# Silu on ScalarE for three of four row groups, and new orders of the work on every engine

## The diff under test

For row groups 1 to 3 ScalarE applies Silu to the gate bank, and VectorE makes one product of the result with the up bank; group 0 keeps the tanh and its two passes. The first Silu waits for all exponentials. A gate bank of those groups is handed back when Silu has read it. All lists are written anew: the same other steps, on the same engines (GpSimd's and VectorE's shares of the quantization are as before, as are the fillers at the start), in another order, from the first head pair on; the filler transposes of the end go from 83 to 47, and the store of group 1 is issued ahead of that of group 0. The diff, with the lists cut to their ends:

```diff
--- before.py
+++ after.py
@@ -39,6 +39,7 @@
 
     LATE = (14, 15)
     PE_TURNED = ((14, 15), (15,), (15,))
+    SILU_FROM = 1
     FULL, EARLY = slice(0, 10), slice(4, 10)
 
...
                         pe.wait_ge(wt_taken, 3)
                 k = 2 * fu + j
-                nc.tensor.matmul(take_bank("gate", k, gate_taken, k + 1)[:, 0:NI], xqT[:, j, :], wgT[:, :], start=True,
+                nc.tensor.matmul(take_bank("gate", k, tanh_done if fu >= SILU_FROM else gate_taken, k + 1)[:, 0:NI], xqT[:, j, :], wgT[:, :], start=True,
                                  stop=True).then_inc(gate_done, 1)
                 nc.tensor.matmul(take_bank("up", k, h_done, k + 1)[:, 0:NI], xqT[:, j, :], wuT[:, :], start=True,
...
-            warm(20); x_turn(0); warm(7); biases(); project(0, 1); project(0, 0); project(1, 1); project(1, 0)
...
-            scores(14, 0); scores(15, 0); values(12); xq_turn(0); oproj(11); gate_up(0, 0); gate_up(0, 1); values(13)
-            oproj(12); turn_on_pe(15, 1, 1); turn_on_pe(15, 1, 0); oproj(13); turn_on_pe(15, 2, 1)
-            turn_on_pe(15, 2, 0); turn_on_pe(14, 0, 1); values(14); values(15); oproj(14); oproj(15); xq_turn(1)
-            turn_on_pe(14, 0, 0); turn_on_pe(15, 0, 0); turn_on_pe(15, 0, 1); gate_up(1, 0); values_late(14)
-            values_late(15); oproj_late(14); oproj_late(15); gate_up(1, 1); hq_turn(0); xq_turn(2); warm_end(5)
-            gate_up(2, 0); gate_up(2, 1); warm_end(30); xq_turn(3); warm_end(7); gate_up(3, 0); gate_up(3, 1); down(0)
-            hq_turn(1); warm_end(5); warm_end(26); down(1); hq_turn(2); down(2); hq_turn(3); down(3); warm_end(5)
-            warm_end(5)
+            warm(20); x_turn(0); warm(7); biases(); project(0, 0); project(1, 0); project(0, 1); project(1, 1)
...
+            scores(15, 1); scores(14, 0); scores(15, 0); values(12); xq_turn(0); oproj(11); oproj(12); gate_up(0, 0)
+            turn_on_pe(15, 1, 0); gate_up(0, 1); values(13); turn_on_pe(15, 1, 1); turn_on_pe(15, 2, 0)
+            turn_on_pe(15, 2, 1); oproj(13); turn_on_pe(14, 0, 1); values(14); values(15); oproj(14); oproj(15)
+            turn_on_pe(14, 0, 0); turn_on_pe(15, 0, 0); turn_on_pe(15, 0, 1); xq_turn(1); values_late(14)
+            values_late(15); oproj_late(14); oproj_late(15); gate_up(1, 0); gate_up(1, 1); warm_end(2); xq_turn(2)
+            warm_end(3); gate_up(2, 0); gate_up(2, 1); warm_end(28); xq_turn(3); hq_turn(0); gate_up(3, 0)
+            gate_up(3, 1); hq_turn(1); down(0); down(1); warm_end(10); hq_turn(2); down(2); warm_end(4); hq_turn(3)
+            down(3)
...
-            moves(9); moves(10); moves(11); moves(12); moves(13); moves(14); store(0); store(1); store(2); store(3)
+            moves(9); moves(10); moves(11); moves(12); moves(13); moves(14); store(1); store(0); store(2); store(3)
...
-            normalise(15, 0); hq_unit(0); hq_sign(0); xq_set(1); hq_set(0); f_root(2); xq_sign(2); xq_unit(2)
-            xq_set(2); f_root(3); xq_sign(3); xq_unit(3); xq_set(3); hq_set(1); hq_unit(2)
...
+            move(14, 2); xq_set(1); normalise(14, 0); hq_sign(0); hq_unit(0); normalise(15, 0); hq_set(0); f_root(2)
+            xq_sign(2); xq_unit(2); xq_set(2); f_root(3); xq_sign(3); xq_unit(3); xq_set(3); hq_set(1); hq_unit(2)
...
 
+            def silu(fu, j):
+
+                k = 2 * fu + j
+                if k == 2 * SILU_FROM:
+                    for c in range(3):
+                        act.wait_ge(exp_done[c], 2 * PAIRS)
+                act.wait_ge(gate_done, k + 1)
+                if k > 1:
+                    act.wait_ge(h_done, k - 1)
+                nc.scalar.activation(th[:, j, :], bank_at["gate", k][:, 0:NI], ACT.Silu).then_inc(tanh_done, 1)
...
-            normalise(15, 2); take_turned(15, 1, 0); take_turned(15, 1, 1); take_turned(15, 2, 1)
-            take_turned(15, 2, 0); take_z(14); take_z(15); take_turned(14, 0, 1); take_xq(1); take_turned(14, 0, 0)
-            take_turned(15, 0, 0); tanh(1, 0); take_turned(15, 0, 1); take_z_late(14); take_z_late(15); tanh(1, 1)
-            take_xq(2); take_hq(0); tanh(2, 0); tanh(2, 1); take_xq(3); tanh(3, 0); tanh(3, 1); output(0); take_hq(1)
-            take_hq(2); output(1); take_hq(3); output(2); output(3)
...
+            exp(15, 1, 1); take_z(12); take_xq(0); exp(14, 0, 0); exp(14, 0, 1); exp(15, 0, 0); tanh(0, 0)
+            tanh(0, 1); normalise(15, 2); take_z(13); take_turned(15, 1, 0); take_turned(15, 1, 1)
+            take_turned(15, 2, 1); exp(15, 0, 1); take_turned(15, 2, 0); take_z(14); take_turned(14, 0, 1)
+            take_z(15); take_turned(14, 0, 0); take_turned(15, 0, 0); take_turned(15, 0, 1); take_xq(1)
+            take_z_late(14); take_z_late(15); silu(1, 0); silu(1, 1); take_xq(2); silu(2, 0); silu(2, 1); take_xq(3)
+            silu(3, 0); silu(3, 1); take_hq(0); take_hq(1); output(0); output(1); take_hq(2); output(2); take_hq(3)
+            output(3)
...
 
+            def swiglu(fu, j):
+
+                k = 2 * fu + j
+                if fu > 1:
+                    dve.wait_ge(hq_steps[fu - 2], UNIT)
+                dve.wait_ge(tanh_done, k + 1)
+                dve.wait_ge(up_done, k + 1)
+                nc.vector.tensor_tensor(hh[:, fu % 2, NI * j:NI * j + NI], th[:, j, :], bank_at["up", k][:, 0:NI],
+                                        ALU.mult).then_inc(h_done, 1)
...
-            invert(15, 1); swiglu1(0, 0); xq_up(1); swiglu2(0, 0); swiglu1(0, 1); swiglu2(0, 1); hq_max(0)
-            hq_scale(0); invert(14, 0); invert(15, 0); hq_inv(0); hq_grid(0); xq_down(1); hq_up(0); hq_down(0)
...
+            invert(14, 0); xq_sign(1); xq_grid(1); xq_up(1); xq_down(1); swiglu1(0, 0); swiglu1(0, 1); swiglu2(0, 0)
+            swiglu2(0, 1); hq_max(0); hq_scale(0); hq_inv(0); invert(15, 0); hq_grid(0); hq_up(0); hq_down(0)
             residual(1); f_stats1(2); f_stats2(2); f_var(2); f_norm(2); xq_max(2); xq_scale(2); xq_inv(2)
-            swiglu1(1, 0); swiglu2(1, 0); xq_grid(2); xq_up(2); residual_late(); xq_down(2); f_stats1(3)
-            swiglu1(1, 1); f_stats2(3); swiglu2(1, 1); f_var(3); hq_max(1); f_norm(3); hq_scale(1); xq_max(3)
-            xq_scale(3); hq_inv(1); xq_inv(3); swiglu1(2, 0); swiglu1(2, 1); xq_grid(3); swiglu2(2, 0); xq_up(3)
-            swiglu2(2, 1); xq_down(3); hq_max(2); hq_unit(1); hq_sign(2); hq_grid(1); hq_sign(1); hq_up(1)
-            hq_scale(2); hq_down(1); hq_inv(2); swiglu1(3, 0); swiglu1(3, 1); swiglu2(3, 0); swiglu2(3, 1); hq_max(3)
-            hq_grid(2); hq_scale(3); hq_up(2); hq_inv(3); hq_down(2); hq_unit(3); hq_set(2); hq_grid(3); hq_up(3)
-            hq_sign(3); hq_down(3); hq_set(3)
+            residual_late(); f_stats1(3); xq_grid(2); xq_up(2); f_stats2(3); xq_down(2); f_var(3); swiglu(1, 0)
+            swiglu(1, 1); hq_max(1); f_norm(3); hq_sign(1); xq_max(3); hq_scale(1); xq_scale(3); xq_inv(3); hq_inv(1)
+            swiglu(2, 0); xq_grid(3); swiglu(2, 1); xq_up(3); hq_unit(1); xq_down(3); hq_grid(1); hq_max(2); hq_up(1)
+            hq_down(1); hq_scale(2); hq_sign(2); swiglu(3, 0); hq_inv(2); swiglu(3, 1); hq_max(3); hq_grid(2)
+            hq_scale(3); hq_up(2); hq_inv(3); hq_down(2); hq_unit(3); hq_set(2); hq_grid(3); hq_up(3); hq_sign(3)
+            hq_down(3); hq_set(3)
 
 
 # ---- launch: eight cores, each with its own share of the batches and all the weights ----
```

More of the change, by code:

```diff
@@ new lines, in _ @@
+            scores(0, 1); scores(0, 2); scores(0, 0); vproj(0); vproj(1); scores(1, 0); scores(1, 2); x_turn(1)
+            vproj(2); project(2, 1); project(2, 0); project(3, 0); scores(1, 1); vproj(3); scores(2, 1); scores(2, 0)
+            vproj(4); project(3, 1); vproj(5); vproj(6); vproj(7); scores(2, 2); project(4, 1); scores(3, 2)
+            scores(3, 0); scores(3, 1); project(4, 0); project(5, 0); project(5, 1); values(0); vproj(8)
+            scores(4, 2); scores(4, 0); scores(4, 1); project(6, 0); oproj(0); project(6, 1); vproj(9); vproj(10)
@@ new lines, in _ @@
+            scores(5, 0); values(1); scores(5, 2); scores(6, 2); scores(5, 1); values(2); scores(6, 0); scores(6, 1)
+            oproj(1); oproj(2); vproj(11); project(7, 0); project(8, 0); project(7, 1); project(8, 1); values(3)
+            scores(7, 1); scores(7, 0); scores(7, 2); oproj(3); vproj(12); vproj(13); values(4); scores(8, 1)
+            scores(8, 0); scores(8, 2); project(9, 1); project(9, 0); project(10, 0); values(5); scores(9, 1)
+            scores(9, 0); scores(9, 2); project(10, 1); project(11, 1); oproj(4); oproj(5); project(11, 0)
@@ new lines, in _ @@
+            scores(10, 0); scores(10, 1); scores(10, 2); values(6); values(7); scores(11, 0); scores(11, 1); oproj(6)
+            oproj(7); project(12, 1); project(12, 0); vproj(14); vproj(15); scores(11, 2); scores(12, 2); values(8)
+            scores(12, 1); scores(12, 0); project(13, 1); project(13, 0); project(14, 1); values(9); scores(13, 1)
+            scores(13, 0); scores(13, 2); project(15, 1); oproj(8); project(14, 0); values(10); scores(14, 2)
```

(77 more changed lines are left out.)

93 lines of the change are left out of this document (2 added, 91 removed).

## The program it belongs to

```python
def attn(x, Qs, Qbs, Ks, Kbs, Vs, Vbs, O, Ob):
    q = einsum('bpd,hdk->bphk', x, Qs) + Qbs      # k and v alike
    scores = einsum('bqhk,bKhk->bhqK', q, k) / sqrt(64)
    attn = softmax(where(causal, -100000., scores))
    z = einsum('bKhk,bhqK->bqhk', v, attn)
    return einsum('bqhk,hkd->bqd', z, O) + Ob

def ffn(x, w_gate, w_up, w_down):                 # I = 352, H = 128
    gate, y = fp4_linear(x, w_gate), fp4_linear(x, w_up)
    return fp4_linear(silu(gate) * y, w_down)

x = x + attn(layernorm(x), ...)                   # x: (16, 512, 128) f32
x = x + ffn(layernorm(x), ...)
```

## The kernel as it stood

| | before |
|---|---|
| median of 3 runs | 184.32 us (183.95 to 185.71) |
| profiled execution, span of the slowest core (core 5) | 181.7 us |
| spans of the 8 cores | 178.6 to 181.7 us |
| busy: PE | 172.5 us (95%) |
| busy: DVE | 155.2 us (85%) |
| busy: ACT | 140.6 us (77%) |
| busy: POOL | 121.2 us (67%) |
| mean granted TensorE clock, core 5 | 0.991 |

### One profiled run, no edit

The page is one execution under the profiler, slowest core; times in us unless marked ns, Lnnn a source line. Parts: engine busy times, 40 slices in busy tenths (PEclk is TensorE's granted clock), DMA queues, the critical chain, the costliest instruction groups (busy, mean ns, idle before and its releaser), DMA issues.

```text
span 181.7 us, 4393 instructions; the slowest of 8 cores (178.6 to 181.7 us)
## 1 busy us (share of the span) xinstructions
PE 172.5 (95%) x1148; PEld 119.2 (66%) x1148; DVE 155.2 (85%) x496; ACT 140.6 (77%) x402; POOL 121.2 (67%) x219
## 2 busy tenths in 40 slices
PE   4859999999999999999999999999999999999984
PEld 4635566555656766557558565666576888789964
DVE  0575899999999989999999999999996469999930
ACT  2086999999989999999999999969978563413050
POOL 3202353959899999898997999969899953316000
PEclk9996999999999999999999999999999999999999
DMA  5966300656845868574747677666764100000012
GB/s 127 203 142 145 98 5 0 179 164 170 227 133 127 219 181 236 130 205 120 206 107 205 189 212 191 186 154 170 220 187 110 32 0 2 0 4 19 10 29 61
DMA packets 21000, 23.20 MB, mean 128 GB/s; under 512 B 10360, under 2 KB 15056, under 8 KB 20976
## 3 DMA queue, kind: packets, MB, share of 16 engines
q1 hardware_dynamic: 15216, 14.82, 30.9%
q0 software_dynamic: 2880, 7.18, 14.8%
q10 hardware_dynamic: 2880, 0.92, 2.2%
HBM read 3.24 MB, written 0.52 MB: 21 GB/s over the span
## 4 chain that ended last, share of the span: by engine, by line
PE 48%; issue 12%; DVE 9%; POOL 5%; ACT 2%; DVEq 1%; POOLq 0%; ACTq 0%
PE bank L359 9%; PE bank L325 9%; PE bank L475 5%; PE bank L301 5%; DVE sc L875 4%; PE bank L461 3%; POOL sc L586 3%; PE bank L428 3%; PE bank L430 3%; POOL pT L219 2%; PE bank L280 2%; DVE w_in L898 2%; PE bank L335 2%; PE bank L282 2%; PE bank L281 2%
## 5 line engine op out<-in xcount | busy, mean ns | idle before, releaser
L666 ACT ACTIVATE sc<-sc,negmax 128x384 f32<-128x384 f32 (+3 forms) x128 | 70.3, 556 | 1.4 <-DVE negmax L875 1.3
L586 POOL TENSOR_SCALAR sc<-sc,rinv 128x384 f32<-128x384 f32 (+1 forms) x96 | 51.1, 546 | 9.6 <-DVE rinv L885 8.7
L875 DVE CUSTOM_DVE_ANT_0 sc<-bank,mask 128x384 f32<-128x384 f32 (+3 forms) x128 | 55.6, 478 | 1.9 <-PE bank L325 1.8
L325 PE MATMUL bank<-k_sb,q_sb 64*128 64x128 f32 (+3 forms) x256 | 41.4, 452 | 0.2 <-DVE negmax L875 0.2
L359 PE MATMUL bank<-pT,v 128*64 128x384 f32 (+2 forms) x248 | 35.4, 406 | 0.0
L325 PEld LDWEIGHTS bank<-k_sb,q_sb 64*128 64x128 f32 x256 | 21.6, 188 | 14.9 <-issue 9.7
L219 POOL DMA_DIRECT2D pT<-squares x48 | 24.7, 518 | 4.5 <-issue 2.5
L219 POOL DMA_DIRECT2D pT<-w_in x42 | 21.7, 519 | 5.0 <-DVE w_in L898 2.9
L666 ACT ACTIVATION_READ_ACCUMULATOR sc<-sc,negmax 128x1 f32 x128 | 24.8, 194 | 0.0
L359 PEld LDWEIGHTS bank<-pT,v 128*64 128x64 f32 x248 | 15.9, 136 | 13.4 <-issue 10.5
L898 DVE STREAM_TRANSPOSE squares<-sc 128x1024 f32<-128x1024 f32 (+1 forms) x23 | 23.4, 1042 | 1.2 <-POOL sc L586 0.4
(11 more groups left out here) (129 smaller groups left out, 294.2 us busy)
## 6 DMA issues: line engine op xcount, KB each, us to landing
pT<-squares SPq DMA_DIRECT2D x70, 80.0 KB, 2.6
pT<-w_in SPq DMA_DIRECT2D x70, 80.0 KB, 2.4
pT<-squares POOLq DMA_DIRECT2D x42, 80.0 KB, 2.6
pT<-w_in POOLq DMA_DIRECT2D x42, 80.0 KB, 2.5
w_in<-in_L_attn_Ks SPq DMA_DIRECT2D x2, 256.0 KB, 7.6
wo_sb<-in_L_attn_O SPq DMA_DIRECT2D x1, 512.0 KB, 6.7
out_x<-y_out SPq DMA_DIRECT2D x4, 128.0 KB, 2.0
pT<-squares SPq DMA_DIRECT2D x10, 48.0 KB, 2.1
```

Source lines behind the costliest of these rows:

```text
L325: last = nc.tensor.matmul(to[a][:, at:at + m], q_sb[rows, hs % 2, P * i:P * i + P], k_sb[rows, hs % 2, 0:m], start=True, stop=True)
L586: last = nc.gpsimd.tensor_scalar(p, p, rinv[:, h % 2, a, i:i + 1], 1.0, ALU.mult, ALU.mult)
L666: last = nc.scalar.activation(p, p, ACT.Exp, scale=-1.0, bias=negmax[:, he % 2, a, i:i + 1], accum_out=rsum[:, he % 2, a, i:i + 1])
L875: last = nc.vector.tensor_tensor_reduce(out=sc[:, h % 2, a, AT[i]:AT[i] + m], in0=bank_at[f"S{c}{a}", h][:, at:at + m], in1=mask[:, SEQ - ...
```

## Timing with the edit

Faster: a run takes 1.3% less time than it did.

| | before | after |
|---|---|---|
| median of 4 runs each, same chip | 184.14 us (183.95 to 185.71) | 182.15 us (181.41 to 182.69) |
| ratio, 95% interval | | 0.987 (0.983 to 0.992) |
| profiled execution, span of the slowest core | 181.7 us (core 5) | 179.6 us (core 3) |
| busy: PE / DVE / ACT / POOL | 172.5 / 155.2 / 140.6 / 121.2 us | 167.4 / 152.9 / 141.9 / 121.7 us |

On one chip in every execution, and on others in some, half of the chip or two of its cores show a mean granted clock of 0.84 to 0.96 and spans of 184 to 202 us whatever the kernel; such halves are left out of every comparison here.

A forecast was written before the change was run, and what follows sets the result against it. The prediction took TensorE to be full through attention and VectorE to be the limit after it. It summed 184.3 - 2.7 (gate passes) - 0.3 (fillers) + 0.5 (table load) = 181.8 us, range 179.7 to 184.0.

The forecast's parts named there:

- What the end was to give: After attention: 2.7 us from six gate passes and 0.3 us from fewer fillers, less 0.5 us for a table load.
- Six gate passes off VectorE are 2.7 us off the end: After attention, VectorE taken as the limit: six passes go at 0.445 us each, 2.7 us less.
- 0.5 us for the table load: Before the first Silu: ScalarE's 1.28 us function table load, beside TensorE's output and gate products, charged at 0.5 us.
- Fewer fillers before the last turns give back 0.3 us: At the end: ten filler transposes in place of 31, up to 0.8 us back, 0.3 us counted.
- Nothing for the new order of attention: Attention stages: TensorE busy without a gap and no work removed, so zero gain, uncertain by about 1.5 us either way.
- The way to the other side: New lists delay attention some 3 us, low clock doubles the last two down products: 187 us; slower by over 1%: 0.16.

The follow-up runs named there:

- new first steps: Lists of before with only the first steps reordered: query weights split and projected before the key weights, no Silu; ratio to before 1.000 (0.996 to 1.004).

## Afterwards

### Why the prediction was right, and where it was not

The prediction said 181.8 us; 182.15 us was measured (0.987 of before, interval 0.983 to 0.992). The total was close by luck: the terms of the sum were wrong in opposite directions. What the end was to give (2.5 us net) gave 0.3 to 0.5, and attention, which was to give nothing, gave 1.6 us on the slowest core.

**Main cause.** Silu for the last row groups and the new orders help only together, and the larger part of the gain is not at Silu but in the cores that meet a low clock near their start. Before, the slowest core was one of them in 21 of 22 executions; their mean span went from 181.0 to 179.9 us, that of the others from 179.1 to 178.7 us. The slowest core's span fell by 2.1 us: 0.5 us of that behind the residual sum of the second batch, 1.6 us ahead of it, before any Silu is applied.

That the parts help only together is shown for the end: from that residual sum to VectorE's last pass it took 27.1 us before, 26.5 with the whole change, 27.8 with Silu alone on the old lists and 28.6 with the new lists alone and tanh kept. With either part alone the spans of the four cores compared rose on average as well, by 1.6 and 1.8 us. The whole change was measured again on another chip at 0.986.

**Six gate passes off VectorE are 2.7 us off the end: the step that failed.** The passes did go, but VectorE's busy time in the end stage fell by 2.16 us only, from 25.84 to 23.68 us; two such passes take 0.89 us and the next one starts 0.80 us after the first of them, so 0.445 us for each was somewhat high. Of these 2.16 us only 0.60 reached the stage, which went from 27.13 to 26.53 us, because idle time rose from 1.29 to 2.85 us. The price of a pass was carried over to the path, on the ground that VectorE is busy for the whole of a 5 us window there; TensorE was busy for the whole of it too. The passes had filled latencies of other engines:

- 0.51 us of wait for the first Silu. Its table load of 1.28 us began only when the gate product was done, although ScalarE stood idle before. With a Silu of one column in an earlier idle gap, which brings the load forward, the stage took 26.1 us in place of 26.5.
- twice 0.33 us for the up products of group 3. They come at the end of a chain through four engines: VectorE's rounding of that group's input ended at 158.95 us, then GpSimd scaled it, TensorE turned it, ScalarE copied it, TensorE multiplied. With an unrelated turn of TensorE moved out of that chain the stage still took 26.5 us, since that turn had stood beside ScalarE's copy.
- 0.29 us for the output product of the last two head pairs, which is added late. This wait stands with the new lists and tanh as well, so it comes from the new order.

**0.5 us for the table load: right** in its size, 0.43 us by the run with the load brought forward. It was not hidden beside the gate products, as the prediction had it: it began only when the gate product was done.

**Fewer fillers before the last turns give back 0.3 us: wrong in its sign.** From VectorE's last pass to the end it took 7.3 us in place of 7.0 on the median core. The fillers before the turn of group 2 went from 31 to 10, but that turn still started 0.9 us after VectorE had its input ready (169.09 and 170.00 us), and the turn of group 3 came 1.20 us after VectorE's last pass, 0.84 before. Without those last 14 fillers the end after VectorE's last pass fell from 7.3 to 6.4 us. With Silu alone and the old counts of 30 and 31 fillers, TensorE ran without a gap and set the end itself, so the cut of the fillers looks like a condition for the gain from Silu rather than an addition to it; this is read from that trace, and fewer fillers on the old lists were not tried.

**Nothing for the new order of attention: wrong.** From the first projection to the second residual sum the slowest core took 135.61 us before and 134.39 after. Silu begins behind that sum, so this is not Silu's. Behind it is a stretch of 3.4 us, on a few cores twice that, between 9 and 17 us into the span, in which the granted clock of many cores is at its lower level. Over all executions a core whose mean clock was under 0.995, which is a core with such a stretch, took 181.0 us before and 179.9 us after; the others went only from 179.1 to 178.7 us. Before, TensorE had no wait of more than 0.2 us from the projections to 100 us on the slowest core, which had the stretch, so what was lost stayed: over the kept profiles with the old lists such cores were 1.55 us behind the others at VectorE's 13th row maximum as at the 7th, and 1.35 us behind at the second residual sum. In the kernel after TensorE waits near 20 us for VectorE's row maxima anyway; the timeline of core 5 (full clock), then of core 3 (with the low stretch):

```profile
20.40 0.66 PE L411 MATMUL bank<-ident,xn 128*128 128x128 f32 x4 [1.14 <-DVE negmax L888]
```

```profile
21.99 0.66 PE L411 MATMUL bank<-ident,xn 128*128 128x128 f32 x4 [0.45 <-DVE negmax L888]
```

The low stretch partly disappears in that wait: with the new lists such cores are 1.73 us behind at the 7th row maximum, 0.93 at the 13th and 0.66 at the residual sum. That the lists of attention shrink the loss is thus shown in traces of several kernels, but on six cores only that had one stretch under the new lists; no run changed the steps near 20 us alone, so that this wait is the cause stays a reading. The new first steps are at most a small part: with the old ones put back into the changed kernel the ratio to before was 0.987 (0.983 to 0.992), against 0.986 with the new ones, and with the new ones alone on the old lists it was 1.000 (0.996 to 1.004). They go with fewer low-clock cores (27% on the old lists, against 51% for before on the same chip), but that alone did not move the slowest core.

**The way to the other side** had the clock falling to its lower level in the waits of the end. In the changed kernel the end stage shows a clock of 1.00, and the last products took 1.58 us as before; it did not come. It did on one core of eight with the new lists and tanh, where TensorE waited for 2.02 us just ahead of the fall; the other cores had the same wait there and kept the clock.

### What to carry to other kernels

When passes are taken off the busiest engine, walk its list behind each of them and ask what the next instruction waits for: here only 0.6 of 2.2 us reached the end. An order tuned to the old load, fillers above all, has to be changed with it, or the saving becomes idle time, as it did with Silu alone. And where the time is that of the slowest of many cores, find what makes that core slow: a change that hides its disturbance can be worth more than one that shortens every core.

### What the runs showed of the hardware

- A table load is executed where it stands in ScalarE's order, behind the wait of the activation that needs it: it began at 150.89 us, when the gate product ended, after 1.31 us of idle time. The Trainium skill, "ScalarE: Activation LUTs", section "Step-by-step: what each stage is for", says that the compiler places the load right before such an activation; the trace agrees. It also puts a change of table at some 2.7 us with a drain; here the Silu starts 0.01 us behind a load of 1.28 us, and the measurement decides. Nor does a drain show ahead of a load: with the load brought forward it started 0.02 us behind the pass before it (143.72 and 143.74 us).
- The low stretch of TensorE's granted clock at the start came on 47% of the cores of before, after 1.91 us without work on the slowest one (the bias rows arrive late). With the new first steps on the old lists it came on 27% of them, with the whole change on 29%, and with the whole change but the old first steps on 44%. What about the first steps does it is open. The Trainium skill, "TensorE: Matmul & The Clock Gate", Part 1, names 1.2 and 2.4 GHz as the two levels; the rows' 0.50 and 1.00 agree.
- With the new lists and tanh, one core of eight met a low stretch inside the end stage (mean clock 0.94 there), behind a wait of TensorE of 2.02 us, and that stage took 30.09 us in place of 28.6.
- At the end of the changed kernel the granted clock falls on some cores only behind TensorE's last product (core 0: product done at 175.7 us, clock 0.91 from 177 to 178 and 0.50 behind it). That costs nothing, but it takes the core's mean clock to 0.997, so a mean a little under 1 need not be a low stretch that cost time.
